# Half of the exponent matmuls and the first pair of exponentials moved ahead of the attention transposes

### Which function is being tuned?

```python
def _L0_gnn_ref(h, adj, W, a):                 # stage 1: graph attention
    wh = h @ W
    e = leaky_relu((wh @ a1)[:, :, None] + (wh @ a2)[:, None, :], 0.2)
    attention = softmax(where(adj > 0, e, NEG_BIG), axis=2)
    return attention @ wh

def mamba2_block(x, ...):                      # stage 2: one chunk of 256 steps, 8 heads
    z, xBC, dt = split(x @ W_in); xh, B, C = split(silu(conv(xBC))); dt = softplus(dt + dt_bias)
    Lmat = exp(segsum(dt * A))                 # per head, 256 x 256, lower triangle
    Y = einsum(C, B, Lmat, xh * dt) + xh * D
    return rmsnorm(Y * silu(z)) @ W_out @ W_lin + b_lin

def _L1_gnn_ref(x, adj, relation, weight, bias):   # stage 3: 4 relations
    return sum_r (relation == r) @ x @ weight[r] + bias

x = x + _L0_gnn_ref(layernorm(x), adj, ...)
x = x + mamba2_block(layernorm(x), ...)
x = x + _L1_gnn_ref(layernorm(x), ..., adj, ...)
x = x + _L1_ffn_ref(layernorm(x), ...)         # stage 4: mixture of 8 experts, best one, limited places
```

### Which lines change?

On TensorE the first group of four heads of exponents is split: heads 0 and 1 now come ahead of `relate(1, 0)` and of the transposes of the probabilities, heads 2 and 3 stay behind the transposes. The second relation of `relate(1, ...)`, which stood between the exponents and the product with `probT`, moves up ahead of the transposes. On ScalarE the exponential of the first pair of heads now comes ahead of the copy of `probT`, the other three stay behind it. Nothing else moves, and no operation is added or dropped.

```diff
--- before.py
+++ after.py
@@ -742,11 +742,14 @@
                     for t in range(T):
                         nc.scalar.activation(prob[:, t, :], e[:, t, :], ACT.Exp, bias=nmax[:, t:t + 1],
                                              accum_out=esum[:, t:t + 1]).then_inc(prob_ready, 1)
+                if b2_ is not None:
+                    exponentials(0, b2_)
+                if b1_ is not None:
                     act.wait_ge(prob_turned, b1_ + 1)
                     need(act, hp_made, b1_)
                     copy(probT[:], bank[0][:, :]).then_inc(probT_ready, 1)
                 if b2_ is not None:
-                    for j in range(H // 2):
+                    for j in range(1, H // 2):
                         exponentials(j, b2_)
                 if b1_ is not None:
                     act.wait_ge(shift1_ready, b1_ + 1)
@@ -1372,10 +1375,12 @@
                                 ins = mm(bank[6][:, j:j + E], w_relT[:, r, k, i * P:(i + 1) * P], gwc[:, k, :],
                                          start=k == 0, stop=k == DK - 1)
                     ins.then_inc(more_made, 1)
+                if b2_ is not None:
+                    expo(range(0, 2), b2_)
                 if b3_ is not None:
                     if b1_ is not None:
                         pe.wait_ge(z_ready, b1_ + 1)
-                    relate(1, range(0, 1))
+                    relate(1, range(0, 2))
                 if b1_ is not None:
                     pe.wait_ge(wh_ready, b1_ + 1)
                     for t in range(T):
@@ -1400,9 +1405,7 @@
                                      gwc[:, k, :], start=k == 0, stop=k == DK - 1)
                     ins.then_inc(lin_more_made, 1)
                 if b2_ is not None:
-                    expo(range(0, 4), b2_)
-                if b3_ is not None:
-                    relate(1, range(1, 2))
+                    expo(range(2, 4), b2_)
                 if b1_ is not None:
                     pe.wait_ge(probT_ready, b1_ + 1)
                     pe.wait_ge(wh_ready, b1_ + 1)
```

### Where does the old version spend its time?

How to read it: one execution, slowest core, us unless ns; L and a number is a source line. 1 busy time by engine, 2 the same in 40 slices (tenths; PEclk the granted TensorE clock), 3 DMA queues, 4 the chain that set the end, 5 groups by cost and what they waited for, 6 DMA issues and landing times.

```text
span 3472.6 us, 60750 instructions
## 1 busy us (share of the span) xinstructions
PE 3346.5 (96%) x18826; PEld 2741.4 (79%) x18826; DVE 2531.6 (73%) x7305; ACT 1745.4 (50%) x3434; POOL 1842.6 (53%) x2172
## 2 busy tenths in 40 slices
PE   7999999999999999999999999996899999999998
PEld 6777777777777777777777777775788888888887
DVE  4888888878888888888888888886344444444444
ACT  3666656655656656656566565663223333333222
POOL 3455555555555565555655556554445555555543
PEclk8999999999999999999999999998899999999999
DMA  3111111111111111111111111110555555555553
GB/s 125 41 38 52 40 46 46 37 37 52 40 39 49 40 40 52 37 46 45 37 52 40 46 46 37 52 37 22 174 195 191 192 195 198 197 192 193 193 194 129
DMA packets 168166, 304.66 MB, mean 88 GB/s; under 512 B 38000, under 2 KB 140400, under 8 KB 149936
## 3 DMA queue, kind: packets, MB, share of 16 engines
q0 software_dynamic: 38272, 196.98, 16.5%
q1 hardware_dynamic: 92880, 72.41, 7.3%
q10 hardware_dynamic: 36960, 34.62, 3.3%
HBM read 250.77 MB, written 53.17 MB: 88 GB/s over the span
## 4 chain that ended last, share of the span: by engine, by line
PE 92%; DVE 3%; issue 2%; POOL 1%; another core or an unknown queue 1%; ACT 1%; DMA 1%; SPq 0%; DVEq 0%; ACTq 0%; POOLq 0%
PE bank L1211 14%; PE bank L1485 14%; PE bank L1499 14%; PE bank L1227 13%; PE bank L1328 7%; PE bank L1444 6%; PE bank L1429 5%; PE bank L1220 4%; PE bank L1411 3%; PE bank L1359 2%; PE bank L1281 2%; DVE decay L901 1%; PE bank L1350 1%; PE bank L1451 1%; PE bank L1474 1%
## 5 line engine op out<-in xcount | busy, mean ns | idle before, releaser
L786 ACT ACTIVATE decay<-bank,w_up 128x256 f32<-128x256 f32 x568 | 269.0, 474 | 700.0 <-PE bank L1485 694.2
L1227 PE MATMUL bank<-w_rel,hT 128*128 128x264 f32 x2048 | 540.7, 397 | 0.0
L1211 PE MATMUL bank<-xn1T,w_in 128*128 128x256 f32 x2304 | 524.1, 382 | 2.9 <-ACT xn1T L637 0.8
L1485 PE MATMUL bank<-zs,w_up 128*128 128x256 f32 x2272 | 503.8, 380 | 0.6 <-ACT zs L637 0.6
L1499 PE MATMUL bank<-w_dn,decay 128*128 128x256 f32 x2272 | 502.1, 379 | 0.0
L1211 PEld LDWEIGHTS bank<-xn1T,w_in 128*128 128x128 f32 x2304 | 433.1, 190 | 61.0 <-issue 1.5
L1485 PEld LDWEIGHTS bank<-zs,w_up 128*128 128x128 f32 x2272 | 432.9, 191 | 60.1 <-issue 0.9
L1499 PEld LDWEIGHTS bank<-w_dn,decay 128*128 128x128 f32 x2272 | 426.2, 190 | 55.1
L1159 DVE TENSOR_TENSOR hT<-bank,w_dn 128x256 f32<-128x256 f32 x142 | 60.3, 425 | 535.9 <-PE bank L1499 535.9
L892 DVE SCALAR_TENSOR_TENSOR conv<-bank,conv_w,conv 128x255 f32<-128x255 f32 (+2 forms) x960 | 426.2, 477 | 20.8
L1227 PEld LDWEIGHTS bank<-w_rel,hT 128*128 128x128 f32 x2048 | 358.6, 190 | 85.7 <-issue 32.8
(11 more groups left out here) (258 smaller groups left out, 5997.0 us busy)
## 6 DMA issues: line engine op xcount, KB each, us to landing
token_rows<-row SPq DMA_DIRECT2D x64, 266.0 KB, 3.0
xT_sb<-in_xT ACTq DMA_DIRECT2D x64, 256.0 KB
x_sb<-in_x ACTq DMA_DIRECT2D x64, 256.0 KB, 3.0
adj_sb<-in_adj SPq DMA_DIRECT2D x64, 256.0 KB, 3.4
adjt_sb<-in_adjT SPq DMA_DIRECT2D x64, 256.0 KB, 3.5
out<-row SPq DMA_DIRECT2D x64, 256.0 KB, 2.4
w_in<-token_rows,idc POOLq DMA_INDIRECT x142
out<-hT,ids POOLq DMA_INDIRECT x142
```

The costliest lines, as they stand in the source:

```text
L786: nc.scalar.activation(hid(f), bank[f % 4][:, 0:GROUP], ACT.Relu, bias=b1[q % 2][:, f:f + 1]).then_inc(hid_ready, 1)
L1211: ins = mm(dst, w_in[:, k, first:first + P], xn1T[:, k, :], start=k == 0, stop=k == DK - 1)
L1227: ins = mm(bank[6 + t][:, 0:GX], hT[:, d, r * N + t * P:r * N + (t + 1) * P], w_rel[:, r, d, :], start=r == 0 and d == 0, stop=r == R - 1 ...
L1485: ins = mm(bank[f % 4][:, 0:GROUP], w1[i][:, k, f * P:(f + 1) * P], xgT[:, k, :], start=k == 0, stop=k == DK - 1)
```

### How long did it take before?

| | |
|---|---|
| time, median of 3 | 3474.83 us (3474.3 to 3480.46) |
| profiled execution, its own time | 3474.3 us |
| profiled execution, span | 3472.6 us |
| PE busy | 3346.5 us (96%) |
| DVE busy | 2531.6 us (73%) |
| POOL busy | 1842.6 us (53%) |
| ACT busy | 1745.4 us (50%) |
| granted TensorE clock, mean | 0.986 |
| TensorE in the chain that ended last | 92% |

### Did it help?

Change in run time: +0.91%.

The changed kernel takes 3507.46 us (median of 6 runs, 3498.6 to 3515.29) against 3474.9 us before (6 runs, 3472.82 to 3480.46). The ratio is 1.0091, 95% interval 1.0079 to 1.0103: slower by about 32 us.

A forecast was written before the change was run, and what follows sets the result against it. The prediction took TensorE, busy 96% of the span, as the bound. Uncovered probT copy (0.35 to 0.45 us), half groups (0.2) and g (0.1) made 0.7 us in 31 steps, 22 us, cut to 17: 3492 us, range 3474 to 3512.

The forecast's parts named there:

- two terms of the sum: TensorE, steps without slot arithmetic: half groups on two row strips each, +0.2 us; head 1 waiting for g, +0.1 us.
- TensorE sets the end, so the change is worth what it does to TensorE's queue: Loop over graphs: TensorE is busy 96% of the span, VectorE 73%; only what TensorE's queue gains or loses counts.
- The steps with slot arithmetic stay as they are, since their wait for x1 swallows the loss: Every second step: TensorE's wait of about 1 us for x1 before the next projection absorbs earlier losses; no change.
- the strongest way to a faster kernel: TensorE's pauses at x1 shrink, half of 31.7 us returns: 3461 us; chance of faster by over 0.2%: 0.14.
- The copy of `probT` is uncovered: 0.35 to 0.45 us: Before the product with probT: two heads' exponents, 0.35 to 0.4 us, face some 0.75 us; TensorE stands 0.35 to 0.45 us.
- Two halves use two of the four row strips, so 0.51 us become 0.7 us: 0.2 us: TensorE's exponents: each half group uses two of four row strips, so 0.51 us becomes about 0.7: +0.2 us.
- Head 1 waits for g: 0.1 us: Early exponents on TensorE: head 1 needs g, ending at 1062.11, where TensorE comes at about 1062.07: +0.1 us.
- x1 gains nothing from the earlier first pair of exponentials: VectorE: first pair about 1 us sooner, but second pair after the probT copy, later than today; x1 gains nothing.
- 22 us, of which a part is hidden, so 17 us: Whole loop: 0.7 us in each of 31 steps makes 22 us; with losses partly hidden, 17 us.
- the discount: Whole loop: losses partly hidden, so the summed 22 us was lowered to 17 us.
- The two terms for the cut: Splitting the exponent group on TensorE: +0.2 us for half groups on two row strips, +0.1 us for head 1 awaiting g.

### Why the direction and the range held, and two terms of the sum did not

The kernel became slower by 0.91% (3474.9 to 3507.46 us) for two reasons, both in TensorE's own queue and both only in the steps without slot arithmetic, which grew from 35.59 to 36.46 us. **Cutting the group of four exponent heads in two, with fp32 matmuls of full height between the halves, costs 0.54 us in such a step; the copy of `probT`, which nothing covers well enough any more, costs 0.33 us.** (The exponents are matmuls of 32 rows, one head in each quarter of the array; `probT` is the transposed attention probabilities, which ScalarE copies and TensorE's next product reads.) Putting one relation (a group of four full-height fp32 matmuls of stage 3) back between the second half and the product with `probT` took the step from 36.46 to 36.13 us: the second part. What was left above the kernel before, 0.54 us, is the first part, and in the kernel before with nothing but the halves set apart by one relation it measured 0.57 us (36.16 us). 31 such steps times 0.87 us are 27 us of the 32 us measured. In the profiles 7 us more lie outside the steps, 3.6 us ahead of the first moved operation and 3.4 us behind the last step's start, so the other 5 us aren't shown to come from the change.

- *TensorE sets the end, so the change is worth what it does to TensorE's queue.* Right: TensorE was busy 96% of the span before and 97% after, and the four places where its queue holds longer add up to the 0.87 us by which a plain step grew.
- *The steps with slot arithmetic stay as they are, since their wait for x1 swallows the loss.* Right: 36.95 us before, 36.93 us after, while the wait for x1 (the attention's output, which VectorE forms ahead of the next graph's projection) went from 31.7 us over 30 waits to none. Nothing was given back for it, as the strongest way to a faster kernel had it: losses took its place. There even a pause for g, the masked product that heads 0 and 1 wait for, was swallowed: they held 0.82 us in place of 0.43 us, because head 1 had to wait. It just fitted: the relation ahead of the projection went from 2.07 us to 1.10 us, and 0.99 us is what it holds without a wait.
- *The copy of `probT` is uncovered: 0.35 to 0.45 us.* Right in mechanism, and just below the lower edge in size: putting one relation back as cover took away 0.33 us. In the rows two heads hold 0.43 us, a little more than the 0.35 to 0.4 us taken for them, and the product comes 0.76 us behind their start, as forecast. With the group of four left whole and the same relation moved away, 0.25 us of it stayed uncovered, and 0.39 us came from a wait for x1.
- *Two halves use two of the four row strips, so 0.51 us become 0.7 us: 0.2 us.* The step that failed, in mechanism and in size: what was to cost was the length of the halves, and what costs is one more change to 32-row matmuls and back. With the group cut where it stood, the halves touching, the step stayed at 35.59 us and both halves took 0.50 us: fewer heads side by side cost nothing there. What costs is one more stretch of 32-row matmuls between matmuls of full height. It holds the queue for 0.43 us with two heads, where four heads elsewhere in the step hold 0.44 us; the group ahead of it and the group behind it hold 0.1 us more each; and the half that stays behind the transposes holds 0.43 us in place of 0.51. That makes 0.55 us. The Trainium skill, "TensorEngine Tiling (Array Packing)", section "Tiling Modes", says that changing the tiling mode drains TensorE. The traces agree with it: the extra stretch costs 0.54 to 0.57 us where a change of height surrounds it, and nothing where it touches the other half. The change of height is enough by itself, without the change of type from fp32 to bf16 that comes with it at the exponents: ahead of the fp32 products of 64 rows the weight load isn't made early either, and 0.1 us is lost too (0.32 us from matmul to matmul in place of 0.22 us).
- *Head 1 waits for g: 0.1 us.* Wrong in the plain steps: the transposes of xs ahead of the early half held 1.03 us in place of 0.93, but g had ended at 1063.66 and the first exponent matmul, which doesn't need g, started at 1063.72. The 0.1 us is the price of entering such a stretch, so it belongs to the point above; that its size was forecast is luck.
- *x1 gains nothing from the earlier first pair of exponentials.* Right for the time, but it left out half of the matter. With ScalarE's order of before and TensorE's as changed, VectorE got the pair later, TensorE waited for x1 in both kinds of step, and they took 37.19 and 37.48 us. The move on ScalarE costs nothing and averts 1.28 us per pair of steps; it gains nothing against the kernel before.
- *22 us, of which a part is hidden, so 17 us.* The sum was 0.7 us a step against 0.87 measured, and the discount had no ground: no part of the loss was hidden in a plain step. The measured 3507 us lay in the range, 15 us above the forecast of 3492 us; 5 of them by the steps, 5 by the discount, the rest outside the plain steps. The two terms for the cut, 0.2 us and 0.1 us, fell 0.24 us short of the 0.54 us measured, and a term for the copy that was 0.07 us too large made up a part of it.

### What carries over to other kernels?

A stretch of small-height matmuls costs nearly the same with 8 matmuls as with 16, and 0.1 us more at each of its two ends: keep such groups whole and touching, and ask of every move how often TensorE changes the height of its matmuls. A piece of independent work between a transpose and the product that needs its copy is worth what it covers, here 0.33 us of a copy of 0.6 us; before it is moved, compare what then stands there (here 0.43 us) with the way there and back (0.76 us). A loss lands only in those steps of a loop that have no slack, so write down the length of each kind of step before and after: the medians separated 0.33 us and 0.54 us where the irregular part of whole times was 7 to 33 us.

### What did the runs show that had not been expected?

- Two heads of exponents (8 matmuls of 32 rows) hold TensorE's queue for 0.43 us and four heads (16 matmuls) for 0.44 us, when fp32 matmuls of full height stand on both sides. Only behind the transposes of the probabilities did four heads hold more, 0.51 us.
- A change of height alone keeps TensorE from loading the next weights early. Between fp32 matmuls of full height the load starts up to 0.22 us ahead of its matmul; where the height goes from 128 to 64 rows at the same type, and at both ends of the 32-row exponents, the load starts with its matmul, and each such change into small height costs 0.09 to 0.10 us.
- In single plain steps ScalarE stands still for up to 9.3 us ahead of its last two exponentials, four to seven times in 2000 us in the other profiles (25.5 us before, 29.3 us with the halves apart), once in the profiled execution of the changed kernel (5.5 us). The profile names "remote" as its end. In the longest pause of the kernel before VectorE stood for 7.1 us too and went on at the same moment, both of them where they wait for TensorE's semaphores, so that pause isn't ScalarE's alone. Instruction fetches aren't its cause: from 310 to 2280 us no kernel's trace has a transfer on an instruction queue. What it is stays open. The number of these pauses explains why one profiled execution was 20 us shorter than the timed runs of the same kernel, and it may be behind the 5 us by which the kernel with the group cut in place was faster with unchanged steps, which isn't shown.
